# Reordered side products, an earlier norm of x1 and later stores in a two-layer selective scan on one core

**Profile.** How to read it: one execution, slowest core, us unless ns; L and a number is a source line. 1 busy time by engine, 2 the same in 40 slices (tenths; PEclk the granted TensorE clock), 3 DMA queues, 4 the chain that set the end, 5 groups by cost and what they waited for, 6 DMA issues and landing times. The chain is left out here.

```text
span 2256.8 us, 24879 instructions
## 1 busy us (share of the span) xinstructions
PE 1843.1 (82%) x6578; PEld 881.2 (39%) x6578; DVE 1989.8 (88%) x1995; ACT 1410.4 (62%) x2167; POOL 1502.6 (67%) x1190
## 2 busy tenths in 40 slices
PE   6697769789897889878896898978898788766896
PEld 2343223334443344333433344433443334322475
DVE  0899999989998899898998899988998989999756
ACT  3666657657766676757766577656766576655431
POOL 0667787867766677776877577766777768686600
PEclk9898979889998999989998999989999899977899
DMA  3323232523234242333325232342423323142353
GB/s 115 81 72 91 65 101 71 156 69 112 65 111 146 61 142 84 105 107 103 93 82 162 68 113 72 102 146 61 142 84 104 108 62 103 28 134 66 127 165 116
DMA packets 110792, 225.47 MB, mean 100 GB/s; under 512 B 10478, under 2 KB 30702, under 8 KB 108860
## 3 DMA queue, kind: packets, MB, share of 16 engines
q1 hardware_dynamic: 110652, 223.87, 33.8%
HBM read 131.03 MB, written 25.69 MB: 69 GB/s over the span
## 5 line engine op out<-in xcount | busy, mean ns | idle before, releaser
L1417 DVE TENSOR_TENSOR_SCAN ring<-PA,carry,bx 128x512 f32<-128x512 f32 x1024 | 1260.4, 1273 | 92.2 <-ACT PA L1313 83.3
L1743 POOL TENSOR_TENSOR ring<-ring,crep 128x1024 f32<-128x1024 f32 x512 | 1208.0, 2359 | 40.9
L1313 ACT ACTIVATE PA<-dx,acol 128x512 f32<-128x512 f32 x1024 | 689.8, 686 | 530.9 <-DVE ring L1417 481.4
L1405 DVE TENSOR_TENSOR bx<-UX,brep 128x1024 f32<-128x1024 f32 x512 | 618.9, 1211 | 93.6 <-PE UX L909 71.1
L1740 POOL COPY carry<-ring 128x2 f32<-128x2 f32 x512 | 108.0, 211 | 457.6 <-DVE ring L1417 454.1
L909 PE MATMUL UX<-u,sel 128*128 128x512 f32 x512 | 284.0, 639 | 51.4 <-POOL u L1731 37.9
L921 PE MATMUL PY<-ring,gather 128*32 128x512 f32 x2048 | 268.8, 647 | 52.9 <-POOL ring L1743 52.9
L816 PE MATMUL PD<-xc,cdiag 128*128 128x512 f32 x512 | 258.3, 637 | 41.8 <-ACT xc L1217 32.3
L816 PE MATMUL PD<-xT,w 128*128 128x512 f32 x352 | 166.7, 606 | 16.6 <-ACT gb L1267 8.6
L827 PE MATMUL PD<-w,hid 128*128 128x256 f32 x704 | 175.4, 385 | 0.0
L816 PEld LDWEIGHTS PD<-xc,cdiag 128*128 128x128 f32 x512 | 102.0, 204 | 184.3 <-issue 184.2
(11 more groups left out here) (147 smaller groups left out, 1681.3 us busy)
## 6 DMA issues: line engine op xcount, KB each, us to landing
dx<-delta SPq DMA_DIRECT2D x256, 256.0 KB, 4.2
brep<-bc_d SPq DMA_DIRECT2D x64, 256.0 KB, 3.8
crep<-bc_d SPq DMA_DIRECT2D x64, 256.0 KB, 3.7
cdiag<-in_cdiag SPq DMA_DIRECT2D x14, 1024.0 KB, 6.0
p<-in_L_attn_x SPq DMA_DIRECT2D x16, 512.0 KB, 4.9
w<-in_h1w SPq DMA_DIRECT2D x16, 512.0 KB, 5.3
w<-in_h2w SPq DMA_DIRECT2D x16, 512.0 KB, 6.4
winx<-in_winT SPq DMA_DIRECT2D x14, 512.0 KB, 4.7
```

Source lines behind the costliest of these rows:

```text
L1313: act.activation(PA[:, g % 3, :], dx[:, k % 3, :], ACT.Exp, scale=acol[:, layer(s), i:i + 1]).then_inc(S["a_ok"], 1)
L1405: dve.tensor_tensor(bx[:, pair % 3], UX[:, k % 2, :].unsqueeze(1).broadcast_to([P, 2, TC]), brep[:, h:h + 2, :], ALU.mult).then_inc(S["bx_ ...
L1417: dve.tensor_tensor_scan(ring[:, g % RING, :], PA[:, g % 3, :], bx[:, g // 2 % 3, g % 2, :], carry[:, layer(s), i:i + 1], ALU.mult, ALU.ad ...
L1743: pool.tensor_tensor(ring[:, g:g + 2, :], ring[:, g:g + 2, :], crep[:, h:h + 2, :], ALU.mult).then_inc(S["mul"], 1)
```

**Starting point.**

| | before |
|---|---|
| time, median of 3 | 2260.92 us (2256.04 to 2261.79) |
| the profiled execution, time | 2258.57 us |
| its span | 2256.8 us |
| granted TensorE clock, mean | 0.919 |
| PE, DVE, ACT, POOL busy | 82%, 88%, 62%, 67% |
| scans (DVE L1417), x1024 | 1260.4 us, 1273 ns each |
| pairs of scan inputs (DVE L1405), x512 | 618.9 us, 1211 ns each |
| first and last scan start | 64.3 and 2134.5 us |

**Computes.**

```python
# x: (1, 4096, 256); mamba has two layers of this block, chained with residuals (ED = 512, 16 states)
def _mamba_block(x, norm_w, Win, conv_w, conv_b, Wx, Wdt, bdt, A_log, Dp, Wout):
    xn = x * rsqrt(mean(x * x, -1) + EPS) * norm_w
    xc, z = split(einsum('bld,ed->ble', xn, Win), 2, axis=-1)
    xc = silu(causal_conv_4_taps(xc) + conv_b)
    dt, Bm, Cm = split(einsum('ble,re->blr', xc, Wx), [64, 80], axis=-1)
    delta = softplus(einsum('blr,er->ble', dt, Wdt) + bdt)
    hs = associative_scan(exp(delta[..., None] * -exp(A_log)), (delta * xc)[..., None] * Bm[:, :, None, :])
    y = einsum('blen,bln->ble', hs, Cm) + Dp * xc
    return einsum('ble,de->bld', y * silu(z), Wout)

xn = layernorm(x);  s = mamba_two_layers(xn);  g = silu(ffn_expert_1(xn));  x = x + s * g
xn = layernorm(x);  s = tanh_rnn(xn);          g = silu(ffn_8_experts(xn)); out = x + s * g
```

**Change tried.**

- The mean square of x1 and its scaling (`ms_norm`, `ms_root` and the power on GpSimd) are done for six of the chunks (1 to 6) one unit earlier, from step 30 on, in the unit in which x1 has been finished; before, they began at step 0 of the unit that transposes it (`trr`). Chunks for which the two units are the same (`near`) stay as they were.
- In units whose head is of the second layer, the transposes and first products of the head come at once, `out` and `z` follow after the first of the `x` products, and two of the `h1` products stand before `dbc`. In units whose head is of the first layer, `out`, `z` and then `trr` come ahead of the `x` products, and both `f2` products come last.
- In the transfer queue, the stores of g and g2 move from inside the unit to behind the loads of the next unit's rows of B and C; the load of the feed-forward weights `f2` moves behind that of `winz`; and the steps at which the queue takes up waits on TensorE become later by 1 to 3. The load of the raw x for `post` moves from step 6 to 7.
- `ffn_chunk`, which nothing calls, goes.

```diff
--- before.py
+++ after.py
@@ -86,16 +86,16 @@
     return s + 1 if s + 1 < NU else None
 
 
-def ffn_chunk(s):
-    if s == 0:
-        return 0
-    return None
-
-
 def near(s):
 
     head = head_unit(s)
     return head is not None and layer(head) == 1 and slot_of(0, chunk(head)) == s - 1
+
+
+def early_norm(s):
+
+    head = head_unit(s + 1) if s + 1 < NU else None
+    return head if head is not None and layer(head) == 1 and not near(s + 1) else None
 
 
 def slot_jobs(s):
@@ -125,27 +125,24 @@
         return out + [(("dl", head, m), 1, 46) for m in range(2)]
     if layer(head) == 0:
         c = chunk(head)
-        trn = [(("trn", c, d), 1, 11) for d in range(DT)]
-        out = [dl[2], h2b[0], dl[3]] if late is not None else dl[2:]
-        out += rows_out + [z[0], trr[0], z[1], trr[1], z[2], x_head[0], z[3], x_head[1]] + (h2b[1:] if late is not None else [])
-        out += [x_head[2], conv[0], x_head[3], conv[1], trn[0], conv[2], trn[1], conv[3]]
-        out += [(("f1", c, m), 2, 30) for m in range(3)] + [(("dbc", head), 4, 36), (("f1", c, 3), 2, 30)]
-        return out + [(("dl", head, 0), 1, 40), (("f2", c, 0), 5, 38), (("dl", head, 1), 1, 46), (("f2", c, 1), 5, 40)]
-    out = [dl[2], trr[0], dl[3], trr[1], x_head[0], x_head[1], rows_out[0], x_head[2], rows_out[1], x_head[3]]
-    out += [z[0], conv[0], z[1], conv[1], z[2], z[3], conv[2], conv[3]]
-    if post is not None:
-        out += [(("tr2", post, d), 1, 25) for d in range(DT)] + [(("wi", post, m), 2, 25) for m in range(DT)]
-        out += [(("h1", post, m), 2, 27) for m in range(4)]
-    out += [(("dbc", head), 4, 34)]
-    if post is not None:
-        out += [(("h2a", post, 0), 5, 38)]
-    out += [(("dl", head, 0), 1, 38)]
-    if post is not None:
-        out += [(("h2a", post, 1), 5, 38)]
-    out += [(("dl", head, 1), 1, 44)]
-    if post is not None:
-        out += [(("h1", post, m), 2, 44) for m in range(4, 8)]
-    return out
+        trn = [(("trn", c, d), 1, 13) for d in range(DT)]
+        trr = [(name, n, 14) for name, n, _ in trr]
+        f1 = [(("f1", c, m), 2, 30) for m in range(MF)]
+        h2b = h2b if late is not None else [None, None]
+        out = [dl[2], dl[3], h2b[0]] + rows_out + z + trr + [trn[0]] + x_head + [conv[0], conv[1], conv[2], trn[1], conv[3], h2b[1]]
+        out += [(("dbc", head), 4, 36), f1[0], (("dl", head, 0), 1, 40), f1[1], f1[2], f1[3], (("dl", head, 1), 1, 46)]
+        out += [(("f2", c, 0), 5, 38), (("f2", c, 1), 5, 40)]
+        return [one for one in out if one is not None]
+    trr = [(name, n, 1) for name, n, _ in trr]
+    x_head = [(name, n, 2) for name, n, _ in x_head]
+    out = [dl[2], trr[0], trr[1], dl[3], x_head[0], rows_out[0], rows_out[1], z[0], z[1], z[2], z[3]]
+    out += [x_head[1], conv[0], x_head[2], conv[1], x_head[3], conv[2]]
+    dbc, heads = [(("dbc", head), 4, 34)], [(("dl", head, 0), 1, 38), (("dl", head, 1), 1, 44)]
+    if post is None:
+        return out + [conv[3]] + dbc + heads
+    h1 = [(("h1", post, m), 2, 27) for m in range(4)] + [(("h1", post, m), 2, 44) for m in range(4, 8)]
+    out += [(("tr2", post, d), 1, 25) for d in range(DT)] + [conv[3]] + [(("wi", post, m), 2, 25) for m in range(DT)]
+    return out + h1[:2] + dbc + h1[2:4] + heads + [(("h2a", post, h), 5, 38) for h in range(2)] + h1[4:]
 
 
 ACT_LAG = 3
@@ -636,20 +633,16 @@
                     yield 3
                     load_h1(post, 0)
                     load_h2(post, 0)
+                    yield 7
+                    load_post_x(post)
                 if head is not None and layer(head) == 0 and chunk(head) >= 3:
                     yield 1
                     load_f1(chunk(head))
-                if post is not None:
-                    yield 6
-                    load_post_x(post)
                 if changes(s + 1):
-                    yield end(s, ("dl", s, ET - 1), 2)
+                    yield end(s, ("dl", s, ET - 1), 4)
                     load_wdt(s + 1)
-                if head is not None and layer(head) == 0 and chunk(head) >= 3:
-                    yield end(s, ("h2b", late, 1), 2)
-                    load_f2(chunk(head))
                 if has_out(s):
-                    yield end(s, ("out", s - 1, 1), 3)
+                    yield end(s, ("out", s - 1, 1), 4)
                     if layer(s - 1) == 0:
                         store_x1(s - 1)
                     if changes(s):
@@ -658,10 +651,13 @@
                     yield end(s, ("out", s - 1, 1), 8)
                     store_x2(post)
                 if changes(s + 1):
-                    yield end(s, ("z", s, ET - 1), 2)
+                    yield end(s, ("z", s, ET - 1), 5)
                     load_winz(s + 1)
+                if head is not None and layer(head) == 0 and chunk(head) >= 3:
+                    yield end(s, ("h2b", late, 1), 5)
+                    load_f2(chunk(head))
                 if changes(s + 2):
-                    yield end(s, ("x", s + 1, ET - 1), 2)
+                    yield end(s, ("x", s + 1, ET - 1), 5)
                     load_winx(s + 2)
                 if s == 0:
                     yield end(s, ("f2", 0, 1), 6)
@@ -694,15 +690,9 @@
                 if post is not None:
                     yield end(s, ("h2a", post, 1), 2)
                     load_h2(post, 1)
-                if head is not None and layer(head) == 0:
-                    yield end(s, ("f2", chunk(head), 1), 6)
-                    store_g(chunk(head))
                 if s == NU - 1:
                     yield end(s, ("h1", post, 7), 1)
                     load_h1(post + 1, 0)
-                if late is not None:
-                    yield max(end(s, ("f2", chunk(head), 1), 6) if layer(head) == 0 else 0, 53)
-                    store_g2(late)
 
             load_x(0)
             for dst, name in ((ident, "ident"), (vecT, "vecT")):
@@ -736,6 +726,11 @@
                         load_b(s + 1, h)
                     for h in range(2):
                         load_c(s + 1, h)
+                head, late = head_unit(s), late_chunk(s)
+                if head is not None and layer(head) == 0:
+                    store_g(chunk(head))
+                if late is not None:
+                    store_g2(late)
                 if s + 1 < NU and post_chunk(s + 1) is not None:
                     load_post(post_chunk(s + 1))
             last = NCH - 1
@@ -1298,10 +1293,12 @@
 
             def norms(s):
                 post, head = post_chunk(s), head_unit(s)
-                if head is not None and layer(head) == 1:
-                    yield from ms_norm(head, end(s, ("out", s - 1, 1), 5) if near(s) else 0)
+                if near(s):
+                    yield from ms_norm(head, end(s, ("out", s - 1, 1), 5))
                 if head is not None and layer(head) == 0:
-                    yield from ln1_apply(chunk(head), 17 if s == 0 else 11)
+                    yield from ln1_apply(chunk(head), 17 if s == 0 else 13)
+                if early_norm(s) is not None:
+                    yield from ms_norm(early_norm(s), 30)
                 if post is not None:
                     yield from ln2_apply(post, end(s, ("out", s - 1, 1), 4 + 9))
 
@@ -1511,14 +1508,14 @@
 
             def rest(s):
                 post, head = post_chunk(s), head_unit(s)
-                if head is not None and layer(head) == 1 and not near(s):
-                    yield from ms_root(head, 1)
                 if head is not None and layer(head) == 0:
                     yield from ln1_stats(chunk(head), 6 if s == 0 else 0)
                 if has_out(s) and layer(s - 1) == 0:
                     yield from first_sum(s, s - 1)
                 if near(s):
                     yield from ms_root(head, end(s, ("out", s - 1, 1), 5))
+                if early_norm(s) is not None:
+                    yield from ms_root(early_norm(s), 30)
                 if post is not None:
                     yield from second_sum(s, post, end(s, ("out", s - 1, 1), 2))
                     yield from third_sum(post, end(s, ("out", s - 1, 1), 4))
@@ -1771,9 +1768,12 @@
                     root(1, 0, "ln1_eps", "ln1_pow", chunk(head) + 1)
                     yield first + 4
                     root(4, 14, "ln1_t3", "ln1_pow2", chunk(head) + 1)
-                if head is not None and layer(head) == 1:
-                    yield end(s, ("out", s - 1, 1), 7) if near(s) else 3
+                if near(s):
+                    yield end(s, ("out", s - 1, 1), 7)
                     root(10, 9, "ms_eps", "ms_pow", ms_count(head) + 1)
+                if early_norm(s) is not None:
+                    yield 32
+                    root(10, 9, "ms_eps", "ms_pow", ms_count(early_norm(s)) + 1)
                 if post is not None:
                     yield end(s, ("out", s - 1, 1), 9)
                     root(3, 12, "ln2_eps", "ln2_pow", post + 1)
```

**Effect.** Faster: a run takes 1.8% less time than it did.

| | before | after |
|---|---|---|
| time, median | 2259.44 us (2256.04 to 2261.79, 4 runs) | 2218.71 us (2217.13 to 2220.33, 4 runs) |
| ratio after to before | | 0.9821 (0.9804 to 0.9838) |
| span of the profiled execution | 2256.8 us | 2215.3 us |
| granted TensorE clock, mean | 0.919 | 0.924 |

The change makes the kernel 40.7 us faster, 1.8%. The 1024 scans cost nearly the same (1260.4 us before, 1258.6 now), and so do the 512 pairs of inputs (618.9 and 617.2 us). First the waits of VectorE over the whole span of the kernel after, the view of the earlier trace rows (us in total, times, longest).

A forecast was written before the change was run, and what follows sets the result against it. The prediction took VectorE to bound the 16 units, with only its idle time to be won. Its sum was 2261 us less 38 and plus 10, about 2233 us, with a range of 2208 to 2262 us.

The forecast's parts named there:

- faster as the likely outcome: Whole kernel: faster was given a chance of 0.76, within 0.3% 0.12 and slower 0.12.
- its two gains: TensorE's norm a unit ahead, 15 to 25 us; the queue's stores behind the rows of B, 15 to 20 us.
- VectorE bounds the units: All 16 units: VectorE bounds them, no work is removed, and only its idle time can be won.
- TensorE's 73.2 us of waits for the norm: TensorE before transposing x1: its waits cause VectorE's 16.1 us for `out` and perhaps 12 us for UX.
- the range of 15 to 25 us: TensorE and VectorE: time expected back from having the norm of x1 a unit ahead.
- the stores behind the rows of B give 15 to 20 us: Transfer queue: moving the stores recovers 15 to 20 us of VectorE's 22.2 us of waits for rows of B.
- the exponentials' waits stay about as they are: ScalarE keeps all its bursts, so the 83.3 us of late exponentials stay about as they are.
- its way to a slower kernel: Unit's edge: late stores hold up loads and spread delta rows, 5 us in 14 units, 70 us, about 2293 us.
- The 10 us taken off for what comes back: ScalarE and queue: some of the gain returns as late exponentials and late transfers behind the stores, 10 us.

**Why the time fell as forecast, and why the reasons held only in part.**

The forecast was 2233 us, with 2208 to 2262 us around it and faster as the likely outcome. The kernel took 2218.7 us, 40.7 us less than before. The time lies in the range, 14 us under the forecast. Of its steps some held and some missed, and that the sum came out so near is in part luck, since its two gains did not come by the paths that it gave.

The main cause of the gain is the new order of the side products, together with the earlier norm, which takes away a stall that the new order would otherwise put in front of the scans. Measured by parts, as ratios to the kernel before:

| parts in the kernel | ratio | us saved |
|---|---|---|
| order alone | 0.9982 | 4.7 |
| norm alone | 0.9980 | 3.5 |
| queue: its stores alone | 0.9937 | 12.7 |
| norm and queue | 0.9939 | 14.0 |
| order and queue | 0.9923 | 18.1 |
| order and norm | 0.9818 | 41.6 |
| all three | 0.9821 | 40.7 |

Order and norm save 8 us if their single gains are added, and 41.6 us together. With the queue in its old form they give all that the change gives. Of the sixteen units, counted from 0, the middle twelve (2 to 13) show how. Beside an even one TensorE prepares a unit of the first layer, beside an odd one a unit of the second, which needs the norm. The new order alone made the six even units 21 us shorter and the six odd ones 13 us longer; with the early norm beside it the odd ones became 18 us shorter than that.

1. **That VectorE bounds the units and that only its waits can be won** held, except that its own small operations became longer. Over twelve units in the middle its waits fell by 51 us, its small operations grew by 13.4 us, and the units became 37 us shorter.

2. **That TensorE's 73.2 us of waits for the norm cause the 16.1 us of waits for `out` and some 12 us of those for UX, so that the earlier norm gives 15 to 25 us** was wrong in its cause. The 73.2 us were read wrongly: only 38.1 us were waits for the norms that the change moves, and the longest, 14.2 us, was at the start of the program, for the layer norm of the input. With the norm alone moved, those 38.1 us went, the wait for `out` stayed at 16.6 us and that for UX fell by 7.7 us in the twelve units; the time fell by 3.5 us. In the old list two `x` products stand in front of the first half of `out` and three in front of its second, and they go through the same two banks. With the new list alone, which has one, the wait for `out` was 0.6 us. But TensorE then stood 6.5 us for the norm in front of the sums in PY that free the ring, and the scans waited 33.8 us for them (6.1 us before). The early norm takes that stall away: 36 us on top of the new list (2255.1 to 2219.5 us), of which 27 us are the scans' waits for the sums (33.8 to 6.5 us), and 23 us on top of the list and the new queue (2241.7 to 2218.7 us). So the range of 15 to 25 us came out for the last of these, by a path that the forecast did not have, and by luck.

3. **That the stores behind the rows of B give 15 to 20 us** named the right wait and missed its worth. With the stores alone moved, the 22.2 us of waits for B went, and 12.7 us were saved, since 9 us came back as waits for exponentials. In the full change the whole new queue, these stores with it, is worth nothing that can be measured: with the old queue and the other two parts the kernel took 2219.5 us. The new order with the early norm had already cut the wait for B from 18.5 to 4.3 us in the twelve units (the new order alone to 3.5 us). The SiLU of g, for which the store waits, then began 108.0 us into unit 6 instead of 112.8, and the longest wait of the queue in that store was 10.4 us instead of 13.3. The forecast added two gains of which one takes what the other had left.

4. **That the exponentials' waits stay about as they are** held in total: 83.3 us before, 78.5 after. It hides two movements. The order and the norm with the old queue brought them from 62.8 to 49.1 us in the twelve units, and with the new queue they were 57.8 us, 8.7 us more. ScalarE waits for spread rows of delta with either queue, 28.7 us in the twelve units with the old one and 21.6 us with the new. With the new one the rows stand behind the store of g and its landing, and the wait ends about 15 us into each odd unit instead of 20. VectorE stood 10.5 us right behind these six waits; with the old queue it stood for no exponential there. That is the collision that the forecast named as its way to a slower kernel. It put that at 5 us in 14 units, 70 us. The trace shows six such places at 1.2 to 2.2 us of VectorE's time, and 4.3 us for B, 3.6 us for `out` and 2.8 us for UX went with the new queue, so that the time stayed as it was.

5. **The 10 us taken off for what comes back** were about right in size, but not for the reason given: 13.4 us went into VectorE's own small operations (the last section), which the forecast did not price at all. They come with the new order, so that they are also part of why it saves so little by itself.

6. **No term for the order** is what the sum missed. The forecast treated the new list as a detail of the norm. It is what removes the waits for `out` and for B, and in the even units, in which the whole gain lies, it and the rest of the change brought the waits for exponentials from 24.4 to 8.4 us (18.5 with the new list alone). That this comes from ScalarE's bursts standing further apart is not shown. They do so in the odd units: in unit 7 the SiLU of z and that of the convolution began 16.5 us apart before and 33 us apart after, yet the waits for exponentials in the odd units grew from 38.2 to 49.3 us. In unit 6, an even one, they were 36 us apart before and 38 us after.

What stays open: why the waits for exponentials fell in the even units, and how much of the new list's gain each of its moves gives. The looser waits in the queue were run only with the stores, so their own share is not known. As the whole queue's part is not measurable on top of the other two, it can only be small here.

**What to carry to other kernels.**

A stall of an in-order engine is worth what its position makes it worth. Six stalls of TensorE, 38 us together, cost VectorE little while the sums stood in front of them (3.5 us were saved by taking them away). Once the sums stood behind the stalls, VectorE's waits for the sums rose by 28 us (6.1 to 33.8 us); so read which work stands next in line behind the stall before pricing it. Gains of parts that act on the same queue or engine don't add: here two parts gave 3.5 and 4.7 us alone and 41.6 together, and a third gave 12.7 alone and none on top.

**What the runs showed of the hardware.**

A small VectorE operation with two inputs in SBUF lasted here as long as the GpSimd operation that was under way. The bias of the second layer norm, 128x4, took 0.14 us where it started ahead of GpSimd's weighing, and 2.19 us where it started just behind it. The timelines of GpSimd and VectorE in the kernel after:

```profile
729.79 2.34 POOL L1740 TENSOR_TENSOR ring<-ring,crep 128x1024 f32<-128x1024 f32 x1
```

```profile
729.96 2.19 DVE L1506 SCALAR_TENSOR_TENSOR sm<-mv,sm 128x4 f32<-128x4 f32 x1
```

The first ends at 732.13, the second at 732.15. In the kernel before, the same operation started at 752.18, ahead of GpSimd's at 752.59, and took 0.14 us. The long form came in all seven places in every kernel with the new list (15.3 us for seven), and in one of seven with the old list (3.0 us for seven); in the kernel before that one, too, started 0.17 us behind GpSimd's operation. In the kernel after the scans and the pairs of inputs, each of which has one large input in PSUM, kept 1271 and 1208 ns beside the same GpSimd operations. By the Trainium skill, page "SBUF — State Buffer", section "Who interferes with whom", a VectorE instruction with two SBUF inputs and a GpSimd instruction that reads SBUF share a port pair, and whichever comes second is blocked until the first is done. The traces agree, with the 2.19 us against 0.14 us above. A shift of that operation by one step was not run.
